# A transformer tower in fp32: T5 column statistics read off the finished rows, expert weights spread by two 32-row tiles, the second exponential ahead of values, the mean of the last norm by linearity

## The chip, the cores and the metric

One Trainium2 chip, all 8 NeuronCores, each running the same program on two of the 16 images, with no exchange between them. The metric is the device time of the slowest core in microseconds, the median of several runs.

## What is computed

Sixteen images of 64 patches, 192 channels, one class token: N = 65 tokens each, T = 130 columns per core. All in fp32.

```python
h = patch_embedding(x); h = concat(cls, h)
h = h + taylor_attention(layernorm(h))
u = layernorm(h)                              # 12 heads of 64, F = 768
for i in range(4):                            # a T5 stack inside one branch
    n = ln1[i] * u * rsqrt(mean(u*u) + eps)
    u = u + softmax(q(n) @ k(n).T + bias) @ v(n) @ attn_o[i]
    n = ln2[i] * u * rsqrt(mean(u*u) + eps)
    y = relu(n @ wi[i]) @ wo[i]
    if i in (1, 3):                           # 8 experts, top 2
        y += sum_e weight[e] * (gelu(n @ w1[e]) @ w2[e])
    u = u + y
h = h + ln_f * u * rsqrt(mean(u*u) + eps)
h = h + attention(concat(layernorm(h), 196 shared tokens))[:65]
h = h + shared_mlp(h) + routed_experts(h)     # on layernorm(h), relu squared, 8 experts, top 2
```

## The kernel before

The program is written per engine, each with its own instruction order, and waits on counting semaphores (`wait(engine, counter, layer, n)`). Activations lie transposed, channels on partitions: a tile [128, 2, 130] holds channels 0 to 127 in its first half and channels 128 to 191 twice (on both 64-row halves) in its second; so the second half of a projection runs as pairs of 64-row matmuls, and `mean_half` (0.5/192) beside `mean_of` (1/192) makes means. Weights stream through a ring of 20 slots, loaded by SyncE as TensorE frees them. PSUM is one tile `bank` with 8 banks.

**T5 norm.** The gain is multiplied into `ug`; the root is applied later. Per layer TensorE starts `q` and `k` with `project0` (first 128 channels, halves of 3 blocks), calls `squares` (two matmuls of means of u*u over all columns, bank 7) and `column_moments` (the same sums as a column per image, tokens on partitions, bank 5), then goes on with the other halves and with `project1_both` (64-row pairs). ScalarE turns bank 7 into `rstd` (Ln, then Exp with -0.5; `inverse_root`) and bank 5 into `rcol` (`column_root`, again Ln and Exp). `rstd` scales k when VectorE evicts it, `rcol` scales scores in `biased` on VectorE and values on ScalarE.

**Softmax.** Four units u (half of the heads, image). VectorE adds the bias (`biased`) and takes the maximum (`largest`), GpSimd subtracts it, ScalarE exponentiates (`exp`), TensorE transposes (`transposed`, L1420), VectorE copies, TensorE makes sums and contexts (`contexts`). Between the exponentials ScalarE evicts four parts of the values (`values`).

**Experts (layers 1 and 3).** TensorE runs the experts in pairs: `two_up(g)` then `two_down(g - 1)`. The token weights go by a transpose to `cwT` [8 rows used, T], and `spread` multiplies it with one-hot selectors `sel` (128 rows, rows from 8 on zero) so that the weight of expert e lies on all 128 partitions: experts 0 to 2 in bank 6, 3 to 5 in bank 7, 6 and 7 in bank 6. ScalarE copies each bank to `cwb` (`spread_weights`, L776) between its Gelus (L786), VectorE and GpSimd multiply one half of the hidden rows each (L1086, L602). `two_up` lets expert e wait for the Gelus of expert e - 2. In the last part of the kernel the routed experts already spread their weights by 32-row tiles: `cwT` and `sel` hold a copy at partitions 0, 32, 64 and 96.

**Last norm.** After layer 3 ScalarE squares u, TensorE makes the moments (bank 7), ScalarE the root, VectorE `xn = u * rstd` (L1096) and `h += xn * ln_f` (L1098), TensorE the mean of h (`ln_mean(2)`, bank 6), VectorE the centred rows `xc` (L910), ScalarE their squares (L678). Meanwhile TensorE projects keys and values of the shared tokens, and ScalarE copies the shared keys to `kcat` (six copies, L799). Then `keys_and_queries` starts with the keys and has the variance (`ln_var`) as its fourth matmul group.

## Time and profile before

| | |
|---|---|
| runs | 270.96 us median of 3 (270.64 to 270.99) |
| profiled execution | 270.38 us; span of its slowest core 268.6 us |
| spans of the cores | 266.8 to 268.6 us, granted clock 0.997 to 1.000 |
| TensorE busy | 255.4 us, 95% |
| VectorE, ScalarE, GpSimd busy | 103.6, 100.9, 52.0 us |
| read from HBM | 41.56 MB, 155 GB/s over the span |

The stages in the span: embedding and first attention to 31 us, layer 0 to 59, layer 1 to 123 (experts from 82), layer 2 to 150, layer 3 to 213 (experts from 173), last norm and keys to 223, shared-token attention to 245, routed experts to the end. In the rows further down, L1207 is the helper `mm`, so a matmul is told by its tiles; every fp32 matmul appears as two instructions. "PEld" rows are weight loads, "SPq" the queue of the weight loads from HBM. Ends of matmuls are modelled, starts are recorded.

### The profile page before, as it was taken

What the parts mean: (1) busy time and instruction counts of PE and PEld (TensorE: products, weight loads), DVE (VectorE), ACT (ScalarE), POOL (GpSimd) and SP (SyncE); (2) the same over time, 40 slices, a digit from 0 to 9 for tenths busy, and PEclk for the clock granted to TensorE, in tenths of its full rate; (3) what the DMA queues carried; (4) which work ended last, traced back from release to release, by engine and by line L of the source; (5) the groups of instructions that cost most, each with busy time, mean ns of one, the idle gap of its engine ahead of it and who ended that gap; (6) DMA issues with size and microseconds to landing.
All of it is one profiled execution on the core that took longest, in us unless ns stands there. A gap on an engine that the chain in (4) does not pass through costs nothing.

```text
span 268.6 us, 7541 instructions; the slowest of 8 cores (266.8 to 268.6 us)
## 1 busy us (share of the span) xinstructions
PE 255.4 (95%) x2842; PEld 216.8 (81%) x2842; DVE 103.6 (39%) x270; ACT 100.9 (38%) x260; POOL 52.0 (19%) x74
## 2 busy tenths in 40 slices
PE   7998999999999999999999999999999898999983
PEld 7987876897688999998488947899999785668973
DVE  2335246434645312011742274433022137673341
ACT  2235037322734232222462246134024046773350
POOL 8000224121310323021311131005134300001100
PEclk9999999999999999999999999999999999999998
DMA  5974999999977399898535863515760000000000
GB/s 139 293 230 110 225 254 260 232 369 320 342 268 232 87 244 252 221 270 254 176 90 165 273 183 91 124 55 115 174 194 0 2 0 4 1 2 2 2 0 17
DMA packets 29586, 42.15 MB, mean 157 GB/s; under 512 B 13840, under 2 KB 21648, under 8 KB 29552
## 3 DMA queue, kind: packets, MB, share of 16 engines
q1 hardware_dynamic: 29408, 41.47, 54.3%
q8 instruction: 24, 0.39, 0.6%
q10 hardware_dynamic: 144, 0.20, 0.2%
q14 instruction: 10, 0.08, 0.1%
HBM read 41.56 MB, written 0.10 MB: 155 GB/s over the span
## 4 chain that ended last, share of the span: by engine, by line
PE 90%; ACT 3%; issue 3%; DVE 2%; POOL 0%; DVEq 0%; ACTq 0%; POOLq 0%
PE bank L1207 84%; PE bank L1420 3%; PE bank L1691 2%; ACT big L848 1%; ACT big L704 0%; ACT big L812 0%; DVE xn L903 0%; ACT kz L691 0%; ACT rstd L634 0%; DVE mx L1130 0%; PE bank L1277 0%; ACT sq L715 0%; ACT rstd L636 0%; DVE uT L966 0%; PE bank L1607 0%
## 5 line engine op out<-in xcount | busy, mean ns | idle before, releaser
L1207 PE MATMUL bank<-big,ring 128*128 128x130 f32 (+1 forms) x644 | 66.2, 280 | 0.8 <-DVE big L1197 0.4
L1207 PEld LDWEIGHTS bank<-big,ring 128*128 128x128 f32 (+1 forms) x644 | 60.0, 170 | 5.5 <-issue 3.4
L1207 PE MATMUL bank<-xn,ring 128*128 128x130 f32 (+1 forms) x384 | 35.7, 279 | 0.8 <-DVE xn L903 0.8
L1207 PEld LDWEIGHTS bank<-xn,ring 128*128 128x128 f32 (+1 forms) x384 | 33.6, 189 | 2.1 <-issue 1.2
L602 POOL TENSOR_TENSOR big<-big 128x390 f32<-128x390 f32 x16 | 17.6, 1116 | 61.3 <-ACT big L786 31.5
L1207 PE MATMUL bank<-ug,ring 128*128 128x130 f32 (+1 forms) x288 | 29.1, 283 | 0.2 <-DVE ug L917 0.2
L1086 DVE TENSOR_TENSOR big<-big 128x390 f32<-128x390 f32 x16 | 12.1, 768 | 42.2 <-ACT big L786 35.4
L1207 PEld LDWEIGHTS bank<-ug,ring 128*128 128x128 f32 (+1 forms) x288 | 25.9, 189 | 2.3 <-issue 1.2
L786 ACT ACTIVATE big<-bank 128x390 f32<-128x390 f32 x32 | 13.7, 501 | 34.9 <-PE bank L1207 34.9
L1207 PE MATMUL bank<-ring,ug 128*65 128x384 f32 (+1 forms) x64 | 20.3, 501 | 0.0
L583 POOL TENSOR_TENSOR big<-big,mx 65x390 f32<-65x390 f32 x16 | 13.3, 834 | 28.2 <-DVE mx L990 28.2
L1207 PE MATMUL bank<-mean_of 128*128 128x128 f32 x98 | 15.9, 319 | 2.3 <-DVE mean_half L865 1.6
L564 POOL TENSOR_SCALAR ug_next<-uT,vec 128x130 f32<-128x130 f32 x14 | 8.4, 615 | 47.8 <-DVE ug L976 42.0
L1207 PEld LDWEIGHTS bank<-mean_of 128*128 128x128 f32 x98 | 14.7, 232 | 2.5 <-issue 2.4
L715 ACT ACTIVATE sq<-uT 128x130 f32<-128x130 f32 x16 | 5.0, 312 | 29.1 <-DVE uT L966 28.8
L1207 PE MATMUL bank<-big,v 128*64 128x65 f32 (+2 forms) x384 | 15.9, 221 | 0.0
L1207 PEld LDWEIGHTS bank<-big,v 128*64 128x64 f32 (+2 forms) x384 | 14.2, 123 | 1.3
L1028 DVE COPY big<-bank 65x390 f32<-65x390 f32 x16 | 8.9, 557 | 10.0 <-PE bank L1420 10.0
L1207 PEld LDWEIGHTS bank<-kz,qT 64*65 64x65 f32 x192 | 6.8, 134 | 7.2 <-issue 7.2
L731 ACT ACTIVATE big<-big 65x390 f32<-65x390 f32 x16 | 8.3, 520 | 11.2 <-POOL big L583 11.2
L1420 PEld LDWEIGHTS bank<-cst,big 65*65 65x65 f32 x96 | 6.9, 138 | 6.2 <-issue 5.7
L1207 PE MATMUL bank<-xc,ring 128*128 128x130 f32 (+2 forms) x112 | 11.3, 282 | 0.4 <-DVE xc L910 0.2
(186 smaller groups left out, 329.2 us busy)
## 6 DMA issues: line engine op xcount, KB each, us to landing
ring<-in_weights SPq DMA_DIRECT2D x50, 576.0 KB, 7.1
ring<-in_weights SPq DMA_DIRECT2D x19, 384.0 KB, 6.0
ring<-in_weights SPq DMA_DIRECT2D x2, 288.0 KB, 6.3
ring<-in_weights SPq DMA_DIRECT2D x4, 128.0 KB, 4.5
ring<-in_weights SPq DMA_DIRECT2D x1, 480.0 KB, 6.8
ring<-in_weights SPq DMA_DIRECT2D x10, 48.0 KB, 3.7
ring<-in_weights SPq DMA_DIRECT2D x7, 64.0 KB, 3.5
ring<-in_weights SPq DMA_DIRECT2D x1, 292.0 KB, 2.7
```

The costliest lines, as they stand in the source:

```text
L564: pool.tensor_scalar(ug_next[:, c, :], uT[:, c, :], vecs(gain, 2 * layer + c), None, ALU.mult).then_inc(n_next.sem, 1)
L583: return pool.tensor_tensor(p, p, x[:, i, h * HB:(h + 1) * HB].unsqueeze(2).broadcast_to([N, HB, N]), op)
L602: pool.tensor_tensor(x, x, over(cwb[:, e, :], FH), ALU.mult).then_inc(e_mulp.sem, 1)
L715: act.activation(sq[:, c, :], uT[:, c, :], ACT.Square).then_inc(n_sq.sem, 1)
L731: act.activation(P[:, h, i, :], P[:, h, i, :], ACT.Exp).then_inc(p_exp.sem, 1)
L786: act.activation(hid[:, slot(e), s * FH:(s + 1) * FH, :], chunks(bank[:, (0, 4)[e % 2] + s], FH), ACT.Gelu).then_inc(e_act.sem, 1)
L848: act.activation(r2[:, p, 0:n, :], chunks(bank[:, p], n), ACT.Relu).then_inc(r_rel, 1)
L1028: dve.tensor_copy(PT[0:N, h, i, :], bank[0:N, u, 0:HB * N]).then_inc(pt_ev.sem, 1)
L1086: dve.tensor_tensor(x, x, over(cwb[:, e, :], FH), ALU.mult).then_inc(e_muld.sem, 1)
L1207: return pe.matmul(dst, lhs, rhs, start=start, stop=stop)
L1420: last = pe.transpose(bank[0:N, u, k * N:(k + 1) * N], P[:, h, i, k * N:(k + 1) * N], ident[0:N, 0:N])
L1691: last = pe.transpose(bank[0:SCH, transposed_bank(u), k:k + N], bP[:, i, s + x, t * SCH:(t + 1) * SCH], ident[0:N, 0:N])
```

## The change

1. `column_moments` is gone. `rows_to_columns(layer)` waits for `rstd` and multiplies it, 65 columns per image, with one column of the identity: a column per image in bank 5, read off any row, since all rows are alike. It stands behind the second halves of q and k. `column_root` becomes `columns`, one Copy; in layer 0 it comes behind the root of the layer norm.
2. ScalarE's order in each layer: exp 0, exp 1, values, exp 2, values, values, exp 3, values.
3. The first expert layers write their weights to four 32-row places (`cw_by_tile`), `cwT` is copied whole, and `spread` uses rows 0 to 31 for even experts (bank 6) and 64 to 95 for odd ones (bank 7). `spread_weights(0)` evicts experts 0, 2, 4, `(1)` 1, 3, 5 and `(2)` 6 and 7; it is called after the Gelus of experts 0, 1 and 3 rather than 0, 2 and 3. `spread_of(e)` is the matching wait of VectorE and GpSimd.
4. Last norm: VectorE makes z = ln_f * u (`y_scaled`), TensorE the mean of z (bank 6) beside the mean of squares (bank 7), split by channel half between the shared key groups. With the old centred rows `xc` = h - mean(h), the new ones are xc + (z - mean(z)) * rstd. h itself is finished by GpSimd and waited for at the end of the attention.

Empty lines are left out of the diff.

```diff
@@ -331,7 +331,8 @@
         e_dn = count("e_dn", E - 1)
-        f_res = sem("f_res")
+        f_z, f_mul = sem("f_z"), sem("f_mul")
+        f_step, f_res = sem("f_step"), sem("f_res")
         b_sc = sem("b_sc")
@@ -409,6 +410,10 @@
             return c.sem, c.at(int(name[-1]), c.per)
+        def spread_of(e):
+            return e % 2 + 1 if e < 2 * FH else 3
         def undivided(u):
@@ -596,7 +601,7 @@
                     for e in range(E):
-                        wait(pool, g_bev, m, e // 3 + 1)
+                        wait(pool, g_bev, m, spread_of(e))
                         wait(pool, e_act, m, 2 * e + 2)
@@ -611,6 +616,12 @@
             pool.tensor_copy(pick.rearrange("p (x c) -> p x c", x=HG), ident[:, DH::HP].unsqueeze(2).broadcast_to([128, HG, HP])).then_inc(c_mem, 1)
+            wait(pool, n_rs, LAYERS, 1)
+            pool.wait_ge(f_z, 2)
+            pool.tensor_tensor(xn[:, :, :], y_scaled[:, :, :], over(rstd[:, :], 2), ALU.mult).then_inc(f_step, 1)
+            pool.wait_ge(f_step, 1)
+            pool.tensor_tensor(hT[:, :, :], hT[:, :, :], xn[:, :, :], ALU.add).then_inc(f_res, 1)
             for k in range(2):
@@ -667,10 +678,10 @@
                                ACT.Copy).then_inc(t_bev, 1)
-            def column_root(layer, eps, scale=1.0):
+            def columns(layer):
                 wait(act, n_ms, layer, 2)
-                inverse_root(rcol[:, :], bank[0:N, 5, 0:IMAGES], eps[0:N], n_rc, scale=scale)
+                act.activation(rcol[:, :], bank[0:N, 5, 0:IMAGES], ACT.Copy).then_inc(n_rc.sem, 1)
             def ln_block(k):
@@ -681,8 +692,9 @@
                     inverse_root(rstd[:, :], bank[:, 7, 0:T], eps56, n_rs, scale=1.0 + EPS6)
-                    column_root(0, eps56, scale=1.0 + EPS6)
                 inverse_root(ln_rstd[:, :], bank[:, 7, 0:T], eps5, l_rs)
+                if k == 1:
+                    columns(0)
             def own_blocks(heads, src, signal):
@@ -722,7 +734,7 @@
                 if not which and layer < LAYERS:
-                    column_root(layer, eps6)
+                    columns(layer)
             def exp(layer, u):
@@ -750,11 +762,14 @@
                 wait(act, n_rc, layer, 1)
-                for u in range(3):
-                    exp(layer, u)
-                    values(V_ORDER[u])
+                exp(layer, 0)
+                exp(layer, 1)
+                values(V_ORDER[0])
+                exp(layer, 2)
+                values(V_ORDER[1])
+                values(V_ORDER[2])
+                exp(layer, 3)
                 values(V_ORDER[3])
-                exp(layer, 3)
                 for u in range(4):
@@ -771,9 +786,12 @@
                     def spread_weights(k):
-                        n = min(3, E - 3 * k)
                         wait(act, g_bc, m, k + 1)
-                        act.activation(cwb[:, 3 * k:3 * k + n, :], chunks(bank[:, 6 + k % 2], n), ACT.Copy).then_inc(g_bev.sem, 1)
+                        if k < 2:
+                            dst, x = cwb[:, k:2 * FH:2, :], chunks(bank[:, 6 + k], FH)
+                        else:
+                            dst, x = cwb[:, 2 * FH:E, :], bank[:, 6:8, 0:T]
+                        act.activation(dst, x, ACT.Copy).then_inc(g_bev.sem, 1)
                     for e in range(E):
@@ -785,8 +803,8 @@
                                            chunks(bank[:, (0, 4)[e % 2] + s], FH), ACT.Gelu).then_inc(e_act.sem, 1)
-                        if e != 1 and e < 4:
-                            spread_weights(e and e - 1)
+                        if e != 2 and e < 4:
+                            spread_weights(min(e, 2))
                     ready(ACT.Ln)
@@ -902,14 +920,12 @@
                     dve.tensor_tensor(xn[:, c, :], ug[:, c, :], rstd[:, :], ALU.mult).then_inc(g_xn.sem, 1)
-            def ln_block(k, meanwhile=None):
+            def ln_block(k):
                 wait(dve, l_mean, k, 1)
...
                     dve.tensor_tensor(xc[:, c, :], hT[:, c, :], bank[:, 6, 0:T], ALU.subtract).then_inc(l_xc.sem, 1)
-                if meanwhile:
-                    meanwhile()
                 if k == 1:
@@ -1076,11 +1092,12 @@
                     step(last)
-                    dve.tensor_tensor(cw, m1[:, :, :], gw[:, :, 2:3].broadcast_to([N, IMAGES, E]), ALU.mult).then_inc(g_cw.sem, 1)
+                    dve.tensor_tensor(cw_by_tile, m1[:, :, :].unsqueeze(2).broadcast_to([N, IMAGES, HG, E]),
+                                      gw[:, :, 2:3].unsqueeze(2).broadcast_to([N, IMAGES, HG, E]), ALU.mult).then_inc(g_cw.sem, 1)
                     wait(dve, g_cwt, m, 1)
-                    dve.tensor_copy(cwT[0:E, :], bank[0:E, 6, 256:256 + T]).then_inc(g_cws.sem, 1)
+                    dve.tensor_copy(cwT[:, :], bank[:, 6, 256:256 + T]).then_inc(g_cws.sem, 1)
                     for e in range(E):
-                        wait(dve, g_bev, m, e // 3 + 1)
+                        wait(dve, g_bev, m, spread_of(e))
                         wait(dve, e_act, m, 2 * e + 1)
@@ -1091,22 +1108,28 @@
                     residual(layer, 1, c, bank[:, 2 + c, 0:T])
+                    if layer == LAYERS - 1:
+                        wait(dve, n_u, layer, 4 - c)
+                        dve.tensor_scalar(y_scaled[:, c, :], uT[:, c, :], vecs("ln_f", c), None, ALU.mult).then_inc(f_z, 1)
+            wait(dve, l_mean, 2, 1)
+            for c in range(2):
+                last = dve.tensor_tensor(ug[:, c, :], y_scaled[:, c, :], bank[:, 6, 0:T], ALU.subtract)
+            step(last)
             wait(dve, n_rs, LAYERS, 1)
-            step(dve.tensor_tensor(xn[:, :, :], uT[:, :, :], over(rstd[:, :], 2), ALU.mult))
             for c in range(2):
-                dve.scalar_tensor_tensor(hT[:, c, :], xn[:, c, :], vecs("ln_f", c), hT[:, c, :], ALU.mult, ALU.add).then_inc(f_res, 1)
+                dve.tensor_tensor(ug[:, c, :], ug[:, c, :], rstd[:, :], ALU.mult).then_inc(f_mul, 1)
+            for c in range(2):
+                dve.wait_ge(f_mul, c + 1)
+                dve.tensor_tensor(xc[:, c, :], xc[:, c, :], ug[:, c, :], ALU.add).then_inc(l_xc.sem, 1)
             dve.wait_ge(c_mem, 7)
-            dve.wait_ge(f_res, 2)
-            def shared_values():
-                dve.wait_ge(b_sc, 2)
-                dve.tensor_copy(vsp[:, :, :, 0:DH], bank[0:SCH, 5, 0:2 * D].rearrange("p (j h d) -> p j h d", j=2, h=HEADS)
-                                ).then_inc(b_scd, 1)
-            ln_block(2, shared_values)
+            dve.wait_ge(b_sc, 2)
+            dve.tensor_copy(vsp[:, :, :, 0:DH], bank[0:SCH, 5, 0:2 * D].rearrange("p (j h d) -> p j h d", j=2, h=HEADS)
+                            ).then_inc(b_scd, 1)
+            wait(dve, l_rs, 2, 1)
+            dve.tensor_tensor(uT[:, :, :], xc[:, :, :], over(ln_rstd[:, :], 2), ALU.mult).then_inc(l_done.sem, 1)
             dve.wait_ge(b_qkv, 1)
@@ -1160,6 +1183,7 @@
             dve.tensor_tensor(y, x, bR[:, g0:g1, i * N:(i + 1) * N], ALU.mult).then_inc(b_end, 1)
+            dve.wait_ge(f_res, 1)
             for c in range(2):
@@ -1251,12 +1275,11 @@
                 return mm(bank[:, b, 0:T], mean_half[:, :], x[:, 1, :], False, True)
-            def column_moments(layer):
+            def rows_to_columns(layer):
+                wait(pe, n_rs, layer, 1)
                 for i in range(IMAGES):
-                    n, dst = slice(i * N, (i + 1) * N), bank[0:N, 5, i:i + 1]
-                    mm(dst, sq[:, 0, n], mean_of[:, 0:1], True, False)
-                    last = mm(dst, sq[:, 1, n], mean_half[:, 0:1], False, True)
+                    last = mm(bank[0:N, 5, i:i + 1], rstd[:, i * N:(i + 1) * N], ident[:, 0:1], True, True)
                 last.then_inc(n_ms.sem, 1)
@@ -1455,13 +1478,13 @@
                 squares(layer, 0)
-                column_moments(layer)
                 if layer:
...
                 project0(wk, ug, 3, 1)
+                rows_to_columns(layer)
                 project1_both(wk, ug, 1, k_full, 2)
@@ -1615,35 +1638,46 @@
                 pe.wait_ge(c_sel, 3)
-                def spread(k):
-                    if k == 2:
-                        wait(pe, g_bev, m, 1)
-                    n = min(3, E - 3 * k)
-                    for j in range(n):
-                        e = 3 * k + j
-                        last = mm(bank[:, 6 + k % 2, j * T:(j + 1) * T], sel[:, e * 128:(e + 1) * 128], cwT[:, :], True, True)
+                def spread(pair, at):
+                    lasts = []
+                    for k in range(2):
+                        e, r = 2 * pair + k, slice(k * D1, k * D1 + HP)
+                        lasts.append(mm(bank[:, 6 + k, at * T:(at + 1) * T], sel[r, e * 128:(e + 1) * 128], cwT[r, :], True, True))
+                    return lasts
+                for pair in range(FH):
+                    lasts = spread(pair, pair)
+                for last in lasts:
                     last.then_inc(g_bc.sem, 1)
-                spread(0)
-                spread(1)
                 for g in range(1, E // 2):
...
                     if g == 1:
-                        spread(2)
+                        wait(pe, g_bev, m, 2)
+                        spread(FH, 0)[1].then_inc(g_bc.sem, 1)
                     two_down(g - 1)
                 two_down(E // 2 - 1)
-            wait(pe, n_sq, LAYERS, 2)
-            moments(7, sq).then_inc(n_ms.sem, 1)
             w = loaded(pe, "b_sc")
...
             n = HEADS * HP
-            for g in range(NG):
+            def shared_keys(g):
                 mm(bank[:, g, 0:SC], wk[:, g * 128:(g + 1) * 128], sc[:, 0:SC], True, False)
+            shared_keys(0)
+            pe.wait_ge(f_z, 1)
+            mm(bank[:, 6, 0:T], mean_half[:, :], y_scaled[:, 1, :], True, False)
+            wait(pe, n_sq, LAYERS, 1)
+            mm(bank[:, 7, 0:T], mean_half[:, :], sq[:, 1, :], True, False)
+            shared_keys(1)
+            wait(pe, n_sq, LAYERS, 2)
+            mm(bank[:, 7, 0:T], mean_of[:, :], sq[:, 0, :], False, True).then_inc(n_ms.sem, 1)
+            pe.wait_ge(f_z, 2)
+            mm(bank[:, 6, 0:T], mean_of[:, :], y_scaled[:, 0, :], False, True).then_inc(l_mean.sem, 1)
+            for g in range(2, NG):
+                shared_keys(g)
             for g in range(NG):
@@ -1655,8 +1689,6 @@
             shared_values(0)
-            pe.wait_ge(f_res, 2)
-            ln_mean(2)
             shared_values(1).then_inc(b_sc, 1)
...
```

## Rows read from the trace of the kernel before

**Rows 1.** The page: busy us of each engine, share of the span, instructions.

```profile
PE 255.4 (95%) x2842; PEld 216.8 (81%) x2842; DVE 103.6 (39%) x270; ACT 100.9 (38%) x260; POOL 52.0 (19%) x74
```

**Rows 2.** The page: shares of the chain that ended last.

```profile
PE 90%; ACT 3%; issue 3%; DVE 2%; POOL 0%; DVEq 0%; ACTq 0%; POOLq 0%
```

**Rows 3.** Waits (engine, line, tile <- releaser: total us, times, longest).

```profile
PE bank L1207 <- ACT sq L715: 1.3, 2, 0.9
...
PE bank L1420 <- ACT big L731: 0.8, 4, 0.2
...
SPq L500 <- PE bank L1207: 107.4, 34, 7.6
```

**Rows 4.** Timeline (start, us, engine, what), layer 1's norm, 59 to 75.5 us.

```profile
60.07 0.23 PE L1207 MATMUL bank<-mean_of,sq 128*65 128x1 f32 x2
...
60.52 3.13 PE L1207 MATMUL bank<-ug,ring 128*128 128x130 f32 x36
60.80 0.31 ACT L636 ACTIVATE rstd<-rstd 128x130 f32<-128x130 f32 x1
```

**Rows 5.** Timeline, last attention's norm, 209 to 227 us.

```profile
221.84 0.37 PE L1207 MATMUL bank<-cst,ln_rstd 128*65 128x1 f32 x4
...
222.07 0.84 PE L1207 MATMUL bank<-ring,uT 128*65 128x192 f32 x4
```

**Rows 6.** Timeline, first expert layer, 86 to 104 us.

```profile
89.70 1.50 PE L1207 MATMUL bank<-cwT,sel 128*128 128x130 f32 x12
...
90.63 0.50 ACT L776 ACTIVATE big<-bank 128x390 f32<-128x390 f32 x1 [3.09 <-PE bank L1207]
...
91.03 0.88 ACT L786 ACTIVATE big<-bank 128x390 f32<-128x390 f32 x2
91.04 4.38 PE L1207 MATMUL bank<-xn,ring 128*128 128x130 f32 x48
...
95.36 0.71 PE L1207 MATMUL bank<-cwT,sel 128*128 128x130 f32 x4
...
96.00 4.43 PE L1207 MATMUL bank<-big,ring 128*64 128x130 f32 x48
```

**Rows 7.** Timeline, 32-row tiles (TensorE, 246 to 262) and 64-row tiles (86 to 104).

```profile
85.63 1.61 PE L1207 MATMUL bank<-xn,ring 64*128 64x130 f32 x24
...
257.25 0.58 PE L1207 MATMUL bank<-cwT,sel 32*128 32x130 f32 x6 [0.17 <-DVE cwT L1191]
```

**Rows 8.** Timeline, softmax of layer 1, 59 to 75.5 us.

```profile
67.67 0.83 POOL L583 TENSOR_TENSOR big<-big,mx 65x390 f32<-65x390 f32 x1 [0.35 <-DVE mx L990]
...
69.13 0.51 ACT L731 ACTIVATE big<-big 65x390 f32<-65x390 f32 x1
...
69.89 0.54 PE L1420 MATMUL bank<-cst,big 65*65 65x65 f32 x6 [0.19 <-ACT big L731]
```

**Rows 9.** Timeline, last norm, 209 to 227 us.

```profile
213.81 0.31 ACT L715 ACTIVATE sq<-uT 128x130 f32<-128x130 f32 x1 [1.03 <-DVE uT L966]
...
214.27 0.46 PE L1207 MATMUL bank<-sq,mean_of 128*128 128x130 f32 x2 [0.95 <-ACT sq L715]
...
214.79 2.84 PE L1207 MATMUL bank<-ring 128*128 128x196 f32 x16
...
215.51 0.31 ACT L636 ACTIVATE rstd<-rstd 128x130 f32<-128x130 f32 x1
...
216.90 1.47 ACT L799 ACTIVATE big<-bank 128x196 f32<-128x196 f32 x6 [1.08 <-PE bank L1207]
...
218.18 0.49 DVE L910 TENSOR_TENSOR xc<-hT,bank 128x130 f32<-128x130 f32 x2 [1.11 <-PE bank L1207]
218.57 0.51 ACT L678 ACTIVATE sq<-xc 128x130 f32<-128x130 f32 x2 [0.20 <-DVE xc L910]
...
219.68 0.39 PE L1207 MATMUL bank<-sq,mean_of 128*128 128x130 f32 x2
```

**Rows 10.** One line's instructions: ns min/median/max, first and last start.

```profile
L1086 DVE TENSOR_TENSOR big<-big x16: 566/585/1286, 91.3 to 205.2; 128x390 f32<-128x390 f32 x16
```

## Prediction

> **What bounds the kernel now.** I read four views, in this order. The page's busy times: TensorE is busy for 255.4 of 268.6 us, VectorE and ScalarE for under 40% [rows 1]. The chain of work that ended last: 90% of it is TensorE, 3% ScalarE, 2% VectorE [rows 2]. So time comes off only where a TensorE instruction disappears, where two run side by side, or where one of TensorE's few waits ends sooner. The waits: of those that this change touches there are two places where ScalarE set the first matmul after a T5 residual (1.3 us in all, the longest 0.9) and four of 0.2 us where the head transposes wait for the softmax exponential [rows 3]. No wait of TensorE is put down to a DMA, while the queue that loads the weights itself waits 107 us for TensorE to free slots [rows 3]: a faster TensorE starts the loads sooner, and they have that much room. The timeline: what each engine does around the four edited places.
>
> A matmul of this fp32 kernel is two instructions in the trace; a full one (128 rows, 130 columns) starts every 0.11 us (twelve between 89.70 and 91.04 [rows 6]), so 0.22 us for a matmul. From the end of an operation on ScalarE to the matmul that waits for it the trace has 0.15 us (213.81 + 0.31 to 214.27 [rows 9]) to 0.25 us (69.13 + 0.51 to 69.89 [rows 8]).
>
> **1. Column statistics (four layers).** Removed: eight 1-column instructions on squares, which in layer 1 take 60.07 to 60.52, 0.45 us [rows 4]; the same 0.45 stands in each layer. Also removed: a Ln and an Exp of 65x2 on ScalarE, replaced by one Copy; ScalarE is not late there. Added: four 1-column instructions on rstd. Their like exists in the last attention (the ln_rstd row turned into columns): four from 221.84, the next matmul at 222.07, so 0.23 us [rows 5]. They move behind the six full matmuls of the second halves of q and k, because they now wait for the finished rstd row. Is that wait free? The moments end at 60.07; twelve instructions of 0.11 are 1.34 us, so TensorE comes to it at 61.41. The Exp of the row ends at 60.80 + 0.31 = 61.11 [rows 4], and with the 0.15 to 0.25 from above TensorE may go on from 61.26 to 61.36: 0.05 to 0.15 us in hand. What is queued behind this wait are the 64-row halves of k and q, on which the whole layer hangs; a wait longer than that would be paid in full. rcol itself comes 0.4 to 0.5 us later than now, but its first reader (VectorE's bias step) starts 4 us later. Layer 0 has the same distances. Sum: 4 x (0.45 - 0.23) = **0.9 us**. Bounds: 0.2 (the wait bites by 0.17 in each layer) to 1.1.
>
> **2. Second exponential ahead of values (four layers).** TensorE's second group of transposes starts at 69.89 after 0.19 us of idling for ScalarE's second Exp, 69.13 to 69.64 [rows 8]; that Exp stands behind an eviction of values, although its input was ready when GpSimd ended at 67.67 + 0.83 = 68.50 [rows 8]. In the new order the Exp runs 68.55 to 69.07 and the transposes start at once: 0.19 each, 4 of them, 0.76. What is late next: the third value eviction keeps its time, since it waits for TensorE's own values and not for the Exp, and ends some 0.6 us before the contexts that need it; the fourth eviction and the first reciprocal move some 0.4 us later, and the output projection, which needs the second quotient, has about 0.25 us left. The 0.09 to 0.18 us gap before the fourth contexts stays, as VectorE's copy makes it. Sum **0.75 us**; bounds 0.3 to 0.8.
>
> **3. Expert weights (two layers with experts).** Before: six full matmuls, 89.70 to 91.04, 1.34 us, and later two more, 95.36 to 96.00, 0.64 us [rows 6]. After: the same number, but each pair on two row tiles of 32 into two banks. The trace has this form in the last routed part: six such instructions in 0.58 us, of which the last lasts 0.275, so one every 0.061 us; 24 instructions on 64-row tiles, 1.61 us, come to 0.058 [rows 7]. First group: 12 x 0.061 = 0.74, 0.60 less. But its cover is not free. The second expert of the next pair (e = 3) waits for both Gelus of expert 1. ScalarE does the first spread copy at 90.63 (0.50) and then those Gelus, 91.03 to 91.91 [rows 6]. TensorE now comes to that wait at 91.04 + 1.34 = 92.38. After the change the signal for the first copy leaves with the fifth matmul of six at double pace, which is the same moment as the third at single pace, so the Gelus still end at 91.91, matmuls can go on at 92.06 to 92.16, and TensorE would be there at 91.78. So 0.28 to 0.38 of the 0.60 is given back, and I take the 0.32 that the shorter delay leaves. Second group: four instructions at about 0.06 plus the same switch cost, 0.64 becomes about 0.30: 0.34. Its new wait is for the second copy, placed behind the Gelus of expert 1, over at 92.4, 2.9 us before it is needed. The multiply of expert 1 now waits for that copy too, by half a microsecond, with 4 us in hand. The wider VectorE write of the weights adds 0.05 us beside TensorE's expert 0 and 1. Sum 2 x 0.66 = **1.3 us**; bounds 0 (tiles do not overlap, and the wait bites) to 2.0 (nothing given back).
>
> **4. Last norm (once).** Now: residual, square, four instructions of moments at 214.27, Ln and Exp to 215.82, three VectorE steps that finish h, the mean of h, two subtractions from 218.18, and at last keys; the variance matmuls start at 219.68 [rows 9]. The change centres z = gain x u instead and adds (z - mean z) x rstd to the old centred rows. Its means run beside the moments. TensorE: free at 214.27 - 0.95 = 213.32; it now does the first shared key group and the two halves of chunk 1 there, which fills the 0.95 us wait. The shared keys' signal took 216.90 - 214.79 = 2.11 us of key work; now 213.32 + 4 x 0.22 + 2.11 = 216.3. ScalarE's six copies last 1.47 and its two squares 0.51 [rows 9], so the variance could start at 216.3 + 1.5 + 0.5 + 0.15 = 218.45. That path alone gives 1.2 us. The other path is VectorE's: the mean of z is there at 215.1, two subtractions (0.25 each, from 0.49 for two [rows 9]) and a step end at 215.8, rstd is there by then; two products and two sums of 0.25 end at 216.9. But GpSimd starts its own two products on 260 columns on the same signal. The trace shows VectorE's two-input operation on 390 columns at 0.57 us at its shortest and 1.29 at its longest, those of the expert weights, which GpSimd multiplies at the same time [rows 10]. At that rate 1.0 us of VectorE work becomes about 2.0: done at 217.8, keys at 218.0, six key instructions later the variance at 218.65. So 219.68 - 218.65 = **1.0 us**. From there to the scores every distance is the same as before. GpSimd's finished h is needed only at the end of the attention, some 25 us later. Bounds: 0.5 (copies and contention both late by another half microsecond) to 1.9 (TensorE's own work, over near 217.4, is the only limit).
>
> That neighbouring long VectorE operations are the price of GpSimd's two products has a rule beside it: the Trainium skill, GPSIMD Engine Reference, section Specifications, says that GpSimd's SBUF interfaces are shared with VectorE, and that VectorE instructions with two SBUF inputs contend. It speaks against putting h on GpSimd here; without contention the part would be worth 1.2, with it 1.0, and by [rows 10] the trace agrees with it.
>
> **Sum.** 0.9 + 0.75 + 1.3 + 1.0 = 3.95, say 4.0 us. The profiled execution took 270.4 us (span 268.6 and 1.8 around it), which becomes 266.4; the median of the runs is 270.96, 0.6 above it, and becomes 267.0.
>
> **Rivals.**
> (a) Given back. Where three cushions are 0.15 to 0.3 us, each may fall: the rstd wait takes half of part 1 (0.45), expert 3's wait takes all of the first spread's gain (0.6 left of part 3), the last norm gives 0.5, part 2 0.6. Sum 2.2: 268.8 us. For it: the margins are worked out from modelled matmul ends. Against it: in-order signals in this trace recur to 0.02 us from layer to layer. Chance 0.15.
> (b) The change doesn't do what it says: the two 32-row tiles run one after the other. Part 3 is 0, sum 2.7: 268.3. Against it: [rows 7]. Chance 0.05.
> (c) More. No give-back in part 3 (1.9), and the last norm bound by TensorE alone (1.9): sum 5.4, 265.5. Against it: the Gelu times of [rows 6]. Chance 0.13.
> (d) Slower: the new wait on rstd in front of the 64-row halves. It is the one place where TensorE newly waits for a chain of three engines in every layer. If each were late by x, the loss is 4x, and the kernel is slower than the bound below once x is over (4.0 + 0.5) / 4 = 1.1 us; at 1.3 us it would be 270.96 - 4.0 + 5.2 = 272.2. For that the Exp would have to end 1.4 us later than [rows 4] has it, and ScalarE has nothing else queued before it. Chance 0.03.
>
> **How the numbers follow.** The forecast case has 0.60, with its own spread of 266.2 to 267.9; 0.04 are left for no measurable change by several small losses. The range takes in (a), (b) and most of (c): 265.6 to 268.9. A difference of 0.2%, 0.54 us, is about what a measurement of this kernel can tell. Faster: all but (d) and those 0.04, 0.93; same 0.04; slower 0.03.
>
> **What the profile would show.** Part 1: four 1-column instructions behind the twelve, no idle time before them, 64-row halves 0.2 us sooner. Part 2: no ScalarE wait before the second transposes. Part 3: twelve 32-row instructions in 0.75 us, then a TensorE wait for the Gelu of some 0.3 us twelve instructions later. Part 4: no wait for the square, the variance about 4.4 us after the first matmul that reads the last square instead of 5.4, VectorE's four steps slow beside GpSimd. It is wrong if idle time before the rstd columns is over 0.2 us a layer, if the 32-row instructions keep 0.11 us, or if a wait shows where none is named.

## The result, and the profile after

| | before | after |
|---|---|---|
| runs, in the same comparison | 270.98 us | 267.43 us (266.36 to 268.35) |
| ratio | 1 | 0.985 [0.982, 0.989] |
| profiled execution, span of its slowest core | 270.38, 268.6 us | 268.35, 266.6 us |
| spans of the cores | 266.8 to 268.6 us | 262.5 to 266.6 us |

The forecast was 267.0 us in a range of 265.6 to 268.9. The same kernel, timed again beside the experiments below, gave 265.96 us against 270.58, ratio 0.983 [0.982, 0.985]. So the total was met; its terms were not, as the stages show.

The first view is the spread of the cores, and it already says that two things have happened. Seven cores gained 3.4 to 5.3 us, and core 0 almost nothing (0.2):

```profile
core 0: 266.6 us, clock 0.994
core 1: 262.5 us, clock 1.000
...
core 3: 262.7 us, clock 0.998
```

The page of the kernel after (its slowest core, 0) gives the busy times that answer to [rows 1] and the chain that answers to [rows 2]:

```profile
PE 253.1 (95%) x2826; PEld 215.3 (81%) x2826; DVE 105.4 (40%) x273; ACT 100.3 (38%) x256; POOL 54.2 (20%) x76
...
PEclk9999799999999999999999999999999999999999
...
PE 87%; issue 4%; DMA 3%; ACT 3%; DVE 2%; SPq 0%; POOL 0%; DVEq 0%; ACTq 0%; POOLq 0%
```

TensorE lost 2.3 us of busy time, the chain's "issue" share (time in which an engine waited for nothing that the profile shows) grew from 3% to 4%, and a DMA stands in it. PEclk is the granted TensorE clock in 40 slices of the span, in tenths of full speed; its fifth slice, 26.7 to 33.3 us, has a 7 on this core. The waits of core 3, an undisturbed core, answer to [rows 3]:

```profile
PE bank L1231 <- ACT sq L727: 0.3, 1, 0.3
```

The four waits for an exponential are gone, the waits for a square fell from 1.3 to 0.3 us, and the wait for the centred rows is 0.3 (0.2 before). On core 0 the same view begins with "issue" (0.2 on core 3), and its timeline has a wait for the first weights of the patch embedding that core 3 lacks:

```profile
PE bank L1231 <- issue: 2.2, 3, 1.2
```

```profile
9.81 2.19 PE L1231 MATMUL bank<-ring,big 128*128 128x192 f32 x12 [1.33 <-DMA ring<-in_weights]
```

Since most stages recur to 0.02 us from core to core (the last three rows of the table to 0.1), distances between recorded starts serve as the measure from here on. A T5 attention runs from the Ln of its norm to the Ln of the next norm, an expert stage from the norm ahead of the experts to the next norm (layer 3: to the eviction `half_y`), the last norm from `half_y` to the copy of `rq`, the last attention from there to the Ln of the routed experts' norm.

| stage | before | after | forecast | measured |
|---|---|---|---|---|
| attention, layers 0, 2, 3 | 21.64, 21.64, 20.24 | 20.92, 20.92, 19.52 | -0.41 each | -0.72 each |
| attention, layer 1 | 20.33 | 19.58 to 21.65 | -0.41 | -0.75 to +1.32 |
| experts, layers 1 and 3 | 43.99, 38.61 | 43.70, 38.33 | -0.66 each | -0.29, -0.28 |
| last norm | 12.66 | 11.65 | -1.0 | -1.01 |
| last attention | 28.63 | 28.28 | 0 | -0.35 |

Where layer 1 is undisturbed this is 4 x 0.72 + 2 x 0.29 + 1.01 + 0.35 = 4.8 us; core 3's span fell by 4.7 (267.4 to 262.7). Core 0 shows less. It is 4.1 us longer than core 1, which is 2.07 in layer 1, 0.30 in the MLP of layer 0 (5.48 us against 5.18), 0.14 at the end and 1.58 ahead of the first T5 norm, where nothing was edited: its first weights come late (9.81 above), and its granted clock is 0.50, the 1.2 GHz level, from 26.0 to 29.4 us, while core 1 keeps 1.00 in the same work; both had been busy for 1.93 of the 2 us before. So part of what core 0 lost has nothing to do with the places of the diff.

### The profile page after: what moved, and what is told of

It is laid out like the page before. It is cut to its first block, busy times and chain, and to the rows that moved or that the text cites. A ratio compares the mean times of both kernels' runs of the same rounds, so it can differ in the third digit from the quotient of the medians.

```text
span 266.6 us, 7519 instructions; the slowest of 8 cores (262.5 to 266.6 us)
## 1 busy us (share of the span) xinstructions
PE 253.1 (95%) x2826; PEld 215.3 (81%) x2826; DVE 105.4 (40%) x273; ACT 100.3 (38%) x256; POOL 54.2 (20%) x76
## 4 chain that ended last, share of the span: by engine, by line
PE 87%; issue 4%; DMA 3%; ACT 3%; DVE 2%; SPq 0%; POOL 0%; DVEq 0%; ACTq 0%; POOLq 0%
PE bank L1231 82%; PE bank L1443 3%; DMA ring<-in_weights 3%; PE bank L1723 2%; ACT big L866 1%; ACT big L716 0%; ACT big L830 0%; DVE xc L1126 0%; DVE xn L921 0%; ACT kz L703 0%; ACT rstd L645 0%; DVE mx L1153 0%; ACT rstd L647 0%; DVE hT L1225 0%; PE bank L1630 0%
## 5 line engine op out<-in xcount | busy, mean ns | idle before, releaser
L1231 PE MATMUL bank<-big,ring 128*128 128x130 f32 (+1 forms) x644 | 66.9, 281 | 1.6 <-issue 0.8
L1231 PEld LDWEIGHTS bank<-big,ring 128*128 128x128 f32 (+1 forms) x644 | 60.7, 171 | 6.2 <-issue 4.2
L1231 PE MATMUL bank<-xn,ring 128*128 128x130 f32 (+1 forms) x384 | 36.3, 280 | 0.8 <-DVE xn L921 0.8
L1231 PEld LDWEIGHTS bank<-xn,ring 128*128 128x128 f32 (+1 forms) x384 | 33.7, 189 | 2.7 <-issue 1.2
L1103 DVE TENSOR_TENSOR big<-big 128x390 f32<-128x390 f32 x16 | 11.7, 731 | 42.0 <-ACT big L804 33.7
L1231 PE MATMUL bank<-big,ones 128*64 128x195 f32 (+3 forms) x104 | 10.9, 320 | 0.4
```

Of the source, the lines that this page charges most:

```text
L1103: dve.tensor_tensor(x, x, over(cwb[:, e, :], FH), ALU.mult).then_inc(e_muld.sem, 1)
L1231: return pe.matmul(dst, lhs, rhs, start=start, stop=stop)
```

## The experiments

**One part alone.** Theory: the parts are independent, and each stage moves only with its own part. Rival: one part's gain passes through another's wait. Each kernel takes one part of the diff and leaves the rest as before (its hunks are those of the diff above).

Columns alone:

> The kernel before with part 1 alone (columns read off rstd). In the changed kernel a layer without experts gets 0.72 us shorter between its two roots (21.63 to 20.92 us in layer 2, core 3), where the prediction had 0.41. Theory: this part brings 0.35 of it, since the four 1-column matmuls stand where the full matmuls change to 64-row tiles and take in about 0.15 us that this change cost anyway: distance 21.28 in layer 2, 4 x 0.35 = 1.4 us in all, 269.6 us. Rival (the prediction): 0.22 a layer, distance 21.41, 0.9 us, 270.1.

Measured 269.58 us against 270.73, ratio 0.9965 [0.9951, 0.9979]. Attention of layer 2: 21.30, that is 0.34 less; the expert stages and the last norm stand as before.

The order of the exponentials alone:

> The kernel before with part 2 alone (second exponential ahead of values). Theory: the wait is 0.35 us a layer, of which the trace shows 0.19 as idle, since the ends of the two matmuls ahead are modelled and weights could not be loaded ahead: distance between the roots of layer 2 21.28, 1.4 us in all, 269.6 us. Rival (the prediction): 0.19 a layer, distance 21.44, 0.75 us, 270.2.

Measured 269.51 us, ratio 0.9956 [0.9937, 0.9974]; attention of layer 2: 21.27, 0.37 less.

The 32-row tiles alone:

> The kernel before with part 3 alone (spread by 32-row tiles). Theory: from the spread to the second two matmuls 0.87 + 4.62 us rather than 1.34 + 4.31, a wait for the Gelus of expert 1 giving 0.3 back, and each of the two layers is shorter by 0.3: 0.6 us in all, 270.4 us. Rival (the prediction): 0.66 a layer, 1.3 us, 269.7. Rival 2: the tiles do not overlap, no gain or a small loss, 271.0 to 271.2.

Measured 270.49 us, ratio 0.9998 [0.9982, 1.0013]: by the time alone no change, by the stages 0.29 and 0.28 less in the two expert stages.

The last norm alone:

> The kernel before with part 4 alone (mean of the last norm by linearity). Theory: 1.0 us up to the scale of the queries (12.66 to 11.65 us from the eviction of the last expert layer's half to it), and another 0.35 because the first maximum of the last attention comes earlier behind its scores: 1.35 us, 269.6 us. Rival: the 0.35 belongs to another part or to the place of the code, and here it is 1.0 us, 270.0.

Measured 269.53 us, ratio 0.993 [0.989, 0.997]. Last norm 11.65, 1.01 less; last attention 28.28, 0.35 less, though nothing in it was edited. So the last 0.35 comes with this part; whether it is the new order of work or only the new place of VectorE's instructions isn't separated. What follows: the four parts add up stage by stage (0.34 + 0.37 is 0.71 of the 0.72), and the theory of independent parts stands. By the times of the slowest core they bring 1.15, 1.22, 0.24 and 1.20 us, 3.8 together, less than the 4.8 of the stages: waits that the last experiments are about lie on top.

**Columns: is it the count of instructions, or the place?** Columns were forecast at 0.22 a layer and gave 0.34. This kernel moves them behind the 64-row halves:

```diff
-                rows_to_columns(layer)
                 project1_both(wk, ug, 1, k_full, 2)
                 project1_both(wq, ug, 0, q_full, 2)
+                rows_to_columns(layer)
```

> The changed kernel with the rstd columns behind the 64-row halves of k and q instead of ahead of them. Theory: the four 1-column matmuls no longer fill the change from full matmuls to 64-row tiles, so that change costs its 0.15 us again and the columns 0.2 beside it: 21.04 to 21.10 us between the roots of layer 2 instead of 20.92, 0.5 to 0.7 us in all. Rival: place does not matter, 20.92. A second rival: k and q are ready sooner by the columns' own time and the layer gets shorter.

Measured 267.22 us, ratio 0.986 [0.982, 0.990], against 265.96 for the same kernel with the columns ahead, timed in another comparison. The attention takes 21.21 instead of 20.92: 0.29 of the 0.34 is lost. Timeline of this kernel, core 3, layer 2 (start and duration in us; in brackets the idle time before it and what ended that):

```profile
123.03 3.04 PE L1231 MATMUL bank<-ug,ring 128*128 128x130 f32 x36
...
126.01 0.40 PE L1231 MATMUL bank<-cst,rstd 128*65 128x1 f32 x4
126.26 0.84 PE L1231 MATMUL bank<-ring,ug 128*65 128x384 f32 x2
126.50 0.17 ACT L684 ACTIVATE rcol<-bank 65x2 f32<-65x2 f32 x1 [2.43 <-PE bank L1231]
126.58 0.88 ACT L752 ACTIVATE qT<-bank 128x390 f32<-128x390 f32 x2
127.23 0.96 PE L1231 MATMUL bank<-kz,qT 64*65 64x65 f32 x24
```

And of the kernel after, same core and layer:

```profile
122.42 1.50 PE L1231 MATMUL bank<-ug,ring 128*128 128x130 f32 x12
...
123.14 0.32 ACT L647 ACTIVATE rstd<-rstd 128x130 f32<-128x130 f32 x1
...
123.76 0.34 PE L1231 MATMUL bank<-cst,rstd 128*65 128x1 f32 x4
...
124.03 1.61 PE L1231 MATMUL bank<-ug,ring 64*128 64x130 f32 x24
...
125.57 0.86 PE L1231 MATMUL bank<-ring,ug 128*65 128x384 f32 x2
125.73 0.88 ACT L752 ACTIVATE qT<-bank 128x390 f32<-128x390 f32 x2 [1.36 <-PE bank L1231]
...
126.38 0.96 PE L1231 MATMUL bank<-kz,qT 64*65 64x65 f32 x24
```

From the first of the 36 projection instructions to the first scores it is 3.96 us after (122.42 to 126.38) and 4.20 with the columns behind. Two places make the 0.24: twelve full and 24 64-row instructions take 1.34 + 1.54 = 2.88 us when the columns stand between them and 2.98 in one piece; and behind them ScalarE's copy of the columns holds up its eviction of q, 0.32 after the last projection instead of 0.16. In the kernel before the 36 took 3.05 in one piece. The starts of single instructions say where the rest is. A full instruction starts 0.11 behind the one before it. The first 64-row one starts 0.20 behind, in the kernel before and with the columns behind, 0.09 more than the pace; with the columns ahead of it, it starts 0.13 behind. And before, the second full instruction after the old columns starts 0.19 behind the first (124.40, 124.59 on core 3), 0.08 more than the pace. So the four columns cost 0.27 where eight cost 0.45, they take in the 0.09 of the change of shape, and the 0.08 behind the old ones goes: 0.18 + 0.09 + 0.08 = 0.35, the 0.34 measured.

**The spread: is the give-back at expert 3's wait the whole of the miss?** Forecast was 0.66 a stage, measured 0.29. Timeline of the kernel after, core 3:

```profile
88.11 0.94 PE L1231 MATMUL bank<-cwT,sel 32*128 32x130 f32 x12
...
88.98 4.69 PE L1231 MATMUL bank<-xn,ring 128*128 128x130 f32 x48
89.14 0.50 ACT L794 ACTIVATE big<-bank 128x390 f32<-128x390 f32 x1 [3.28 <-PE bank L1231]
89.53 0.88 ACT L804 ACTIVATE big<-bank 128x390 f32<-128x390 f32 x2
...
93.60 0.49 PE L1231 MATMUL bank<-cwT,sel 32*128 32x130 f32 x4
...
94.02 0.66 PE L1231 MATMUL bank<-big,ring 128*64 128x130 f32 x8
```

Beside [rows 6]: the twelve took 0.87 us instead of 1.34, the 48 up-projections 4.62 (88.98 to 93.60) instead of 4.32, the last four 0.42 instead of 0.64. No idle time is listed among the 48, but narrow windows, in which a line begins with a single instruction, show the steps (same core; the third instruction after 90.31 starts at 90.74):

```profile
87.91 0.27 PE L1231 MATMUL bank<-big,ring 128*128 128x130 f32 x1
88.11 0.38 PE L1231 MATMUL bank<-cwT,sel 32*128 32x130 f32 x2
...
90.31 0.59 PE L1231 MATMUL bank<-xn,ring 128*128 128x130 f32 x2
90.55 0.46 PE L1231 MATMUL bank<-xn,ring 128*128 128x130 f32 x2
```

A change of shape shows as starts 0.20 to 0.22 apart instead of 0.11: once ahead of the twelve (87.91 to 88.11), once behind their first pair, once at the first up-projection and once at the second (88.98 to 89.19). At the thirteenth and fourteenth up-projection, the second expert of the pair, the steps are 0.24 and 0.19: that is the wait for the Gelus, 0.20 in all. To take the give-back away, this kernel lets the Gelus of expert 1 go ahead of the first spread copy:

```diff
-                        if e != 2 and e < 4:
-                            spread_weights(min(e, 2))
+                        if e == 1:
+                            spread_weights(0)
+                            spread_weights(1)
+                        elif e == 3:
+                            spread_weights(2)
```

> The changed kernel with both spread copies of ScalarE behind the Gelus of expert 1, so that TensorE does not wait for them at expert 3. Theory: the 0.31 us that the two matmul groups after the spread gained in length come back: 4.62 us from the first of them to the last spread becomes 4.3, and each expert layer is 0.3 shorter (43.70 to 43.4 between its roots), 0.6 us in all on an undisturbed core. Rival: the wait there is for the multiplies or something else, and the distance stays or grows, as the multiplies of expert 0 start 0.9 us later.

Measured 265.79 us, ratio 0.9805 [0.977, 0.984]; stages 43.50 and 38.12, another 0.20 and 0.21 less. Its timeline, core 3:

```profile
87.65 0.94 PE L1234 MATMUL bank<-cwT,sel 32*128 32x130 f32 x12
88.52 4.49 PE L1234 MATMUL bank<-xn,ring 128*128 128x130 f32 x48
...
92.94 0.49 PE L1234 MATMUL bank<-cwT,sel 32*128 32x130 f32 x4
```

The 48 now take 4.42 us, and the twelve still take 0.87. The two long steps at the second expert are gone (0.11 each), so the wait was real, was 0.20, and came home whole; the 0.10 that the 48 keep over 4.32 is the long step at the second up-projection, still there. So the rest of the miss is the price of going to 32-row tiles and back.

**The last norm: what does GpSimd beside VectorE cost?** In the kernel after, core 3:

```profile
212.03 0.99 DVE L1123 TENSOR_TENSOR ug<-ug,rstd 128x130 f32<-128x130 f32 x2 [0.17 <-ACT rstd L647]
212.12 0.76 POOL L622 TENSOR_TENSOR xn<-y_scaled,rstd 128x260 f32<-128x260 f32 x1 [1.36 <-ACT rstd L647]
...
212.95 1.03 DVE L1126 TENSOR_TENSOR xc<-xc,ug 128x130 f32<-128x130 f32 x2
213.02 0.80 POOL L624 TENSOR_TENSOR hT<-hT,xn 128x260 f32<-128x260 f32 x1
...
214.23 0.91 PE L1231 MATMUL bank<-xc,ring 128*128 128x130 f32 x6 [0.30 <-DVE xc L1126]
```

The second of VectorE's two products by itself, from a narrow window:

```profile
212.25 0.78 DVE L1123 TENSOR_TENSOR ug<-ug,rstd 128x130 f32<-128x130 f32 x1
```

The four steps are not slow alike: the first and third last 0.29 and 0.28 us, the second and fourth, each begun while a product of GpSimd runs, last 0.78 and 0.82, and end 0.15 us after it (GpSimd to 212.88 and 213.82, VectorE to 213.02 and 213.97). So each GpSimd instruction holds up one VectorE step until it is over.

The experiment starts GpSimd once VectorE is done:

```diff
-            wait(pool, n_rs, LAYERS, 1)
-            pool.wait_ge(f_z, 2)
+            wait(pool, l_xc, 2, 2)
```

> The changed kernel with GpSimd's two products for h held back until VectorE's centred rows are done. Theory (shared access): VectorE's four steps take about 1.1 us rather than 1.95 (212.03 to 213.98 on core 3), the keys start 0.8 us sooner, and the distance from the last half's eviction to the scale of the queries falls from 11.65 to between 11.3 (ScalarE's six copies then set the variance) and 10.9. Rival: VectorE's steps are slow by themselves, and nothing changes: 11.65.

Measured 266.12 us, ratio 0.982 [0.978, 0.986]; last norm 11.29, 0.36 less, nothing lost later. Its timeline, core 3:

```profile
212.04 0.50 DVE L1122 TENSOR_TENSOR ug<-ug,rstd 128x130 f32<-128x130 f32 x2 [0.17 <-ACT rstd L646]
212.46 0.49 DVE L1125 TENSOR_TENSOR xc<-xc,ug 128x130 f32<-128x130 f32 x2
212.56 1.47 ACT L816 ACTIVATE big<-bank 128x196 f32<-128x196 f32 x6 [0.64 <-PE bank L1230]
...
213.86 0.55 ACT L688 ACTIVATE sq<-xc 128x130 f32<-128x130 f32 x2
```

The four VectorE steps take 0.91 us (212.04 to 212.95) instead of 1.95, and only 0.36 of the 1.04 arrives, since ScalarE's six copies are next: they take 1.47 us from 212.56, and the square behind them starts at 213.86, as it did at 213.85 in the kernel after. What came is TensorE's share: its keys, which wait for `xc`, start at 213.77 instead of 214.23, and the variance stands six instructions behind them.

**Both repairs together**, and the kernel after once more beside them:

> The changed kernel once more, on the chip and in the rounds of the three kernels below, so that they can be compared with it. Theory: its stages repeat to 0.02 us except layer 1, where cores wait for weights by up to 2 us, and the time is 266.5 to 267.5 us. Rival: that wait was of one run, all cores take 19.6 us in layer 1 here, and the time is 266.0.

> The changed kernel with both Gelus of expert 1 ahead of the spread copies and GpSimd's products behind VectorE's centred rows. Each alone shortened its stages by 0.42 us (two expert layers) and by 0.36 us (last norm). Theory: they lie in different stages and add: 0.78 us less than the changed kernel of this call, about 265.8 to 266.2. Rival: the sooner start exposes more waiting elsewhere, and less than 0.5 is left.

Measured 265.96 us, ratio 0.9833 [0.982, 0.985], and 265.46 us, ratio 0.9811 [0.980, 0.983]. The stages add: 43.50, 38.12 and 11.29. By its stages the second should be 2 x 0.20 + 0.36 = 0.76 us ahead of the first; its median is 0.5 ahead, and it is the fastest kernel of this study. The kernel after by itself took the rival's 266.0 and not the 266.5 to 267.5 of the theory, but the rival's reason fails: its cores take 19.52 to 20.55 us in layer 1, so the wait is there again, smaller and on other cores.

**The waits in layer 1.** In the kernel before, the layer-1 attention took 20.24 to 20.55 us; after, it takes 19.58 on cores 1, 3 and 6, 20.96 on core 5 and 21.65 on core 0. Timeline of the kernel after, core 5:

```profile
74.00 0.94 PE L1231 MATMUL bank<-big,ring 128*128 128x130 f32 x6
...
76.30 2.28 PE L1231 MATMUL bank<-big,ring 128*128 128x130 f32 x18 [1.36 <-issue]
```

And of core 1, which is undisturbed:

```profile
73.98 3.20 PE L1231 MATMUL bank<-big,ring 128*128 128x130 f32 x24
```

The output projection breaks off after six instructions, and no semaphore or load is named. The same stands at 68 us ahead of the first values on core 0. From 27 to 80 us the DMA row of the page's 40 slices reads 9 throughout, so the weight loads fill their engines there. Theory: TensorE reaches operands whose loads now come too late, because it is faster. Rival: the loads are not the cause. Three kernels bear on it. The first draws the two loads of layer 0's output projection into the middle of the 24 small ones of `a_o`:

```diff
+                early = {12: "o0", 18: "oc0"} if name == "a_o" else {}
...
+                    if n in early:
+                        j = LOAD[early[n]]
+                        for dst1, src1 in sources(early[n], ring[:, j, :]):
+                            sp.dma_start(dst1, src1).then_inc(s_w[j], 16)
```

> The changed kernel with the two loads of layer 0's output projection issued between the 24 small loads of the first attention's output weights, where the DMA engines are busy for 0.24 to 0.45 of the time (18 to 24 us), so that all later loads move forward. Theory: on the slowest core about 1.3 us of the gain is lost because TensorE, now sooner, waits in layer 1 for its weights (core 0 takes 21.65 us between the two pre-attention roots and pre-FFN roots there, core 1 19.58). Then no core waits there, every core takes 19.6, and the time is 266.1 +- 0.4 us. Rival: the cores differ by something else (clock, another core's traffic), and the time stays at 267.0 to 267.5.

Measured 269.59 us, ratio 0.9945 [0.992, 0.997], slower than the kernel after by 2.2 and 3.6 us of its two comparisons. Layer 1 fell to 19.52 to 19.95 on every core, also on the three whose first norm came no later (33.3 to 33.7 us: 19.53, 19.68, 19.53). On the other five it came 3 to 6 us later: TensorE now waits for `a_o`, and on just these five the granted clock is then 0.50 for 3.4 to 6.8 us. Waits of its slowest core:

```profile
PE bank L1236 <- DMA ring<-in_weights: 3.6, 2, 3.2
```

The second takes bytes away: only 64 columns of the keys' weights of layer 1 are loaded, and its keys are made with the weights of the queries.

> The changed kernel without most of one weight load: of the keys' weights of layer 1 only 64 of 1152 columns are loaded, and layer 1 projects its keys with the queries' weights instead, so its output is not the reference's; the work of every engine is the same. That takes 0.54 MB, near 1.9 us at the 280 GB/s of that stretch, out of the queue ahead of the weights that layer 1 waits for. Theory (loads): every core takes 19.5 to 19.7 us in layer 1, and the time is 1 us or more under the changed kernel. Rival (clock or another cause): the layer-1 stage still spreads from 19.5 to 21.

Measured 266.33 us, ratio 0.984 [0.983, 0.986]. The wait did not go: layer 1 took 19.53 to 21.10, and on the slowest of them, core 1, TensorE stops for 1.08 us at the same place, six instructions into the output projection.
The third is the kernel with both repairs, and issues 17 of the 24 small loads of `a_o` from ScalarE's queue (in four groups of 5, 3, 6 and 3), so that the large ones stand further ahead:

```diff
-                for dst, src in sources(name, ring[:, k % RING, :]):
+                for dst, src in sources(name, ring[:, k % RING, :])[BY_ACT if k == A_O else 0:]:
...
+            def small_loads(n):
+                for _ in range(n):
+                    act.dma_start(*a_o_parts.pop(0)).then_inc(s_w[A_O], 16)
...
             ready(ACT.Ln)
+            small_loads(5)
```

> The kernel with both edits of the run before, and 17 of the 24 small loads of the first attention's output weights issued by ScalarE in the gaps of the patch embedding instead of by SyncE, so that the large loads behind them are issued 7 us sooner and fill the stretch from 18 to 24 us in which the DMA engines are busy for 0.24 to 0.56. Theory (loads): the waits of layer 1 go, 19.5 to 19.6 on all cores, and the small loads still land ahead of their use at 25.7 us: 1 us less than the run before, near 264.9. Rival: the small loads share the engines with the large ones and land late, as in the run with two loads drawn forward, and the stage up to the second norm grows from 33.3 to 35 us or more: no gain, or slower than the run before.

Measured 266.39 us, ratio 0.9855 [0.983, 0.988]. The profile is of the longest of its five executions, 269.82. Layer 1 took 19.53 us on six cores (19.68 to 20.56 with both repairs alone) and 19.96 on two, but the first T5 norm came at 34.0 to 38.0 us on seven cores instead of 32.7 to 34.0, and the experts of layer 1 took 43.77 instead of 43.50. On the latest core, 5, TensorE waits for no load but 1.3 us for ScalarE's `hT`, and the granted clock is 0.50 from 26.7 to 33.6 us. The second queue bought nothing in all (both repairs alone: 265.46); the Trainium skill, DMA: Bandwidth & Descriptors, Issuing engines are not separate DMA queues, says that loads from several engines' queues end up on the same 16 DMA engines and interleave, and this run agrees: a load of 8 KB lands 7.7 us after its issue from ScalarE and 8.3 us after one from SyncE, where it took 5.4 in the kernel after.

What follows: where the loads are drawn ahead, the waits of layer 1 go, in two kernels, and 0.5 MB less ahead of them does not remove them. So the bytes queued ahead are not by themselves the cause. The kernel after itself shows the wait at another place in its second profile, in the second projection of layer 0's MLP, core 4. And the kernel with the 32-row tiles alone, which up to here runs the unedited attention, shows it too, on core 4 (21.37 us in layer 1; VectorE is named, but the quotients with which the projection starts on other cores were done 1.9 us before):

```profile
55.34 2.95 PE L1231 MATMUL bank<-big,ring 128*128 128x130 f32 x24 [1.59 <-issue]
```

```profile
76.51 2.92 PE L1215 MATMUL bank<-big,ring 128*128 128x130 f32 x24 [1.28 <-DVE big L1040]
```

So does the kernel with the last norm alone (20.82 to 20.83 on three cores, and on core 6 another 0.97 us at 55.56 without a releaser). The wait is therefore not the change's alone, but it comes more often with it: layer 1 is 0.3 us or more above the least seen (20.24 and 19.52) on 5 of 24 cores of the kernels before, tiles alone and norm alone, and on 10 of 16 of the kernel after in its two profiles.

One candidate was seen only in the traces and not tried: instructions arrive by DMA too (the page after has 23 packets of a queue of the kind "instruction", 0.38 MB; that they are TensorE's is inferred), and a packet of it lands at 74.1 to 75.0 us on core 5, just before the projection goes on at 76.30, while on core 3, which has no wait, it lands at 72.4 to 73.4. With the tiles alone it starts at 73.8 us on the core that waits and at 70.4 to 72.3 on the others. That would be an instruction fetch slowed by the weight loads. It stays open.

## Why the prediction came out

The forecast of 267.0 us lies 0.4 from the measured 267.43 and 1.0 from the second comparison's 265.96. It holds as a sum of misses, and that is luck: parts 1, 2 and 4 gave 1.6 us more than forecast and part 3 gave 0.7 less, and waits that no step had took back 0.2 us of the surplus in one comparison and 1.25 in the other.

**Part 1, forecast 0.9, measured 4 x 0.34 = 1.4 (shown, columns alone).** The step "4 x (0.45 - 0.23)" was sized too small: the columns cost 0.27 rather than 0.23, and the term it lacked is the 0.17 that the 3.13 us group of [rows 4] holds beyond its pace, 0.09 at the change from full rows to 64-row tiles and 0.08 behind the old columns. Twelve full instructions there are 1.34 and leave 1.79 for 24; 24 by [rows 7] are 1.61, or 0.18 less. Both rows were at hand. The step on the wait was right: the Exp ended at 123.46 in layer 2, the columns began at 123.76 without an idle entry. Rival (d), slower by a late `rstd`, falls.

**Part 2, forecast 0.75, measured 4 x 0.37 = 1.5 (shown, the order alone).** The mechanism was right, the size was not: the step took the idle figure of [rows 8], 0.19, for the whole loss. That figure counts from a modelled end. By starts, the values' matmul and the transposes behind it stood 0.99 us apart before and stand 0.64 apart now. Core 3, layer 2, before and after:

```profile
132.78 0.81 PE L1207 MATMUL bank<-ring,ug 128*65 128x384 f32 x2
...
133.77 0.54 PE L1420 MATMUL bank<-cst,big 65*65 65x65 f32 x6 [0.19 <-ACT big L731]
```

```profile
130.90 0.81 PE L1231 MATMUL bank<-ring,ug 128*65 128x384 f32 x2
...
131.34 0.58 PEld L1443 LDWEIGHTS bank<-cst,big 65*65 65x65 f32 x6 [0.30 <-issue]
131.54 0.52 PE L1443 MATMUL bank<-cst,big 65*65 65x65 f32 x6
```

The first weights of the transposes are now loaded 0.20 us ahead of the matmul; before, load and matmul began 0.03 apart, at 133.74 and 133.77. So what the late exponential held up was the weight load too.

**Part 3, forecast 1.3, measured 0.29 + 0.28 = 0.6 (shown, the tiles alone).** Rival (b), tiles that don't overlap, falls: the twelve take 0.87, not 1.34. The give-back was right in kind and place, twelve instructions behind the spread, but 0.20 for a forecast 0.28. Two steps failed: "12 x 0.061 = 0.74" left out the changes of shape, which cost 0.09 ahead of the twelve, 0.13 in them and 0.10 behind them, and for the second group 0.34 was forecast and 0.22 came. That makes 0.47 - 0.09 - 0.10 - 0.20 + 0.22 = 0.30 for a stage that gained 0.29. The bound "nothing given back" was optimistic too: with the Gelus first the stage gains 0.49, not 0.94.

**Part 4, forecast 1.0, measured 1.01 in the norm, and 0.35 behind it (shown, the norm alone).** VectorE's four steps were forecast at 2.0 us beside GpSimd and took 1.95. The size was right, the picture was not: the forecast made every step twice as long, where two keep their time and two wait for the end of a GpSimd product. The experiment without GpSimd beside them gives 0.91, and the stage 0.36 less, where the forecast had 0.2 for that (1.2 without contention, 1.0 with it). The Trainium skill, GPSIMD Engine Reference, Specifications, says that the two share their SBUF interfaces and that VectorE's two-input steps contend; these runs agree. The step "from there to the scores every distance is the same" missed: the first maximum of the scores starts 1.11 us after the scores before and 0.76 after them now. Before and after, core 3:

```profile
222.67 1.54 PE L1207 MATMUL bank<-big,kz 64*65 64x261 f32 x12 [0.20 <-ACT kz L691]
223.78 0.70 DVE L1130 TENSOR_REDUCE mx<-bank 65x2 f32<-65x522 f32 x1 [0.54 <-PE bank L1207]
```

```profile
218.41 1.54 PE L1231 MATMUL bank<-big,kz 64*65 64x261 f32 x12 [0.20 <-ACT kz L703]
219.17 0.70 DVE L1153 TENSOR_REDUCE mx<-bank 65x2 f32<-65x522 f32 x1 [0.19 <-PE bank L1231]
```

Twelve score instructions of the same shape stand ahead of it in both; why they signal 0.35 sooner isn't explained.

**The term that no step had.** Sum of the parts on an undisturbed core: 4.8 us, for 4.0 forecast. The medians kept 4.6 in one comparison and 3.55 in the other. "SPq has that much room" was read as "loads can't matter"; the room was there, and yet TensorE waits 0.3 to 2 us in layer 1 on some cores, and core 0 lost 1.6 us ahead of every edit, by late first weights and a stretch at the lower clock. Neither rival (a) nor (c) describes it: (a) gave back on every core at the edited places, and the loss is on part of the cores at places the diff doesn't touch. It is the prediction's own last sign of being wrong, a wait where none is named; and since such waits stand in kernels with unedited early layers too, how much of them the change brought isn't known.

## What to carry to other kernels

Take the cost of a removed wait from the distance of two recorded starts, with the same distance of an undisturbed neighbour beside it, and not from the idle figure. A group that mixes tile shapes hides the change between them (0.1 to 0.2 us here): price it both when instructions move across it and when a new tile shape is brought in. When a slowest core gains less than the others, compare stages core by core before any term of the sum is blamed, and look whether the same loss stands in kernels that don't have the edit.

## What the runs showed of the hardware

- Full fp32 instructions (0.11 us each) followed at once by 64-row pairs: 36 took 3.05 us before and 2.98 with the columns behind; with four 1-column instructions between the shapes the two groups took 2.88. Around a change between full, 64-row and 32-row shapes, starts are 0.20 to 0.22 us apart instead of 0.11, as a rule for two steps. Twelve 32-row instructions between full ones took 0.87 for 0.74 by their pace, and 0.19 more fell ahead of and behind them.
- VectorE's two-input step on 128x130 took 0.25 us alone (two in 0.50). Begun while a GpSimd product on 128x260 ran, it took 0.78 and 0.82 and ended 0.15 after it. Those products took 0.76 and 0.80 there and 0.69 and 0.74 when started behind VectorE's steps.
- TensorE breaks off for 0.3 to 1.6 us with no releaser while the DMA engines are 90% busy or more with weight loads, on other cores and at other places from one execution to the next (76.30 on core 5, 55.34 on core 4).
- The granted clock fell to 0.50 in the first attention of single cores: from 26.0 to 29.4 us on core 0 of the kernel after, with TensorE busy for 1.93 of the 2 us before, as on core 1, where it stayed 1.00.
